# A transformer block with two mixture-of-experts layers: a new opening sequence, moved steps and loads begun one stage ahead

## The edit

Loads: the first four of the ring buffers (`k.xin`), the four buffers of the answers (`k.yt`) and their semaphores now belong to the whole kernel. At the end of each front SyncE waits for GpSimd's sends and issues the loads of the first four pairs (8 DMAs) ahead of the barrier; `experts` loads the other four itself. At the end of `experts` SyncE waits for that stage's sends and issues the first four chunks of the answers, for the attention stage or for `combine`. The weights that the first front reads, and two buffers of the attention stage, lie in the same memory while it isn't otherwise used.

Combine: 16 chunks of 512 KB and 12 buffers in place of 8 pieces and four; a chunk is stored by itself.

First front: GpSimd's sends are in another order, VectorE's rewrites stand later in the step (the odd chunk's, which stood ahead of `hot`, behind `gates(m + 5)`), `tables` moves from step 8 to the end of step 7, and `tables_out` in step 8 from behind the second pass of `gates` to behind the first.

Attention stage: the steps -3 to 0 are written out as `opening`, on VectorE, ScalarE, TensorE and GpSimd. The residual, moments and scales of group 0 come in two halves, ScalarE runs one exponential ahead of all, the attentions of groups 0 and 1 follow each other with transposes of other groups inside, and the gating of group 0 comes behind both. Step 1 has an order of its own. In the other steps the odd chunk's rewrite moves behind `phi_k(a, 0)`, `phi_k(a, 1)`, `shifts_a` and `largest`. `tables`, `table` and `tables_out`, which stood in step 8, stand in step 7.

The core of the diff, in the order SyncE, GpSimd, VectorE, ScalarE, TensorE of `front`, then `experts` and `combine`:

```diff
         ys_v = ys_v.rearrange("(b p i) d -> p b i d", i=GT, p=P)
         xa = sb("xa", [P, TILES, D])
+        k.xin = sb("xin", [P, AHEAD, 2, ROW])
+        k.yt = sb("yt", [P, 4, CHUNK, 2 * D])
+        k.x_in = [[sem(f"x{n}_in{r}") for r in range(RING)] for n in range(2)]
+        k.y_in = [[sem(f"y{n}_in{r}") for r in range(4)] for n in range(2)]
...
+def load_x(nc, sp, k, n, xin, xs, first, pairs, free=None, turn=None):
+    _, at = nc.values_load_multi_w_load_instructions(
...
+        if free is not None:
+            sp.wait_ge(free[r], turn)
+        for t in range(2):
+            sp.dma_start(xin[r][:, t], slot_rows(xs)[:, ds(at[2 * q + t], 1)].rearrange(
+                "p j c -> p (j c)")).then_inc(k.x_in[n][r], 16)
+def load_y(sp, ys, c, buffer, done):
+    sp.dma_start(buffer, ys[:, c // 2, c % 2 * CHUNK:(c % 2 + 1) * CHUNK]).then_inc(done, 16)
...
-                    for c in range(CHUNKS):
-                        wait(sp, x2r, c - 3)
-                        sp.dma_start(yt[c % 4][:], ys[:, c // 2, c % 2 * CHUNK:(c % 2 + 1) * CHUNK]
-                                     ).then_inc(y_in[c % 4], 16)
+                    for c in range(4, CHUNKS):
+                        sp.wait_ge(x2r, c - 3)
+                        load_y(sp, ys, c, yt[:, c % 4], y_in[c % 4])
...
                     sp.dma_start(xs[ds(at_[e], P), :], xs[pad:pad + P, :]).then_inc(pads, 16)
                 sp.wait_ge(pads, 16 * E)
+                sp.wait_ge(sent1, 16 * TILES)
+                load_x(nc, sp, k, n, [k.xin[:, r] for r in range(AHEAD)], xs, 0, range(AHEAD))
...
                 if n == 0:
                     for g in range(GROUPS):
-                        first(g)
-                        second_choice(g)
+                        first(2 * g)
+                        if g >= 2:
+                            second_choice(2 * g - 1)
+                        first(2 * g + 1)
+                        second_choice(2 * g)
+                        if g in (0, GROUPS - 1):
+                            second_choice(2 * g + 1)
                 else:
-                    for s in range(-3, GROUPS):
-                        if 0 <= s + 1 < GROUPS:
+                    scales_a(0, 0)
+                    scales_a(0, 1)
+                    scales_a(1)
+                    scales(0)
+                    scales_a(2)
+                    scales(1)
+                    scales_a(3)
+                    for s in range(GROUPS):
+                        if 2 <= s + 1 < GROUPS:
                             scales(s + 1)
-                        first(s)
-                        if s + 3 < GROUPS:
+                        first(2 * s)
+                        first(2 * s + 1)
+                        if 3 < s + 3 < GROUPS:
                             scales_a(s + 3)
-                        second_choice(s)
+                        second_choice(2 * s)
+                        second_choice(2 * s + 1)
                 pool.wait_ge(sent1, 16 * TILES)
...
                     if s == GROUPS:
-                        tables()
-                    rewrite(2 * (s - 1))
+                        tables_out()
                     gates(m + 1)
                     outs(2 * (s - 1) - 1)
-                    if s == GROUPS:
-                        tables_out()
+                    rewrite(2 * (s - 1))
                     gates(m + 2)
-                    rewrite(2 * (s - 1) + 1)
+                    if s == 1:
+                        rewrite(1)
...
+                    if s == GROUPS - 1:
+                        tables()
                     gates(m + 5)
+                    if s > 1:
+                        rewrite(2 * (s - 1) + 1)
...
+                def features(a):
+                    phi_q(a, 0)
+                    phi_q(a, 1)
+                    shifts(a - 1)
+                    shifts_a(a + 1)
+                    phi_k(a, 0)
+                    phi_k(a, 1)
+                def choose(s):
+                    largest(s)
+                    indices(s)
+                    hot(s)
+                def opening():
+                    for h in range(2):
+                        residual(h)
+                        moments_a(0, h)
...
+                    phi_q(0, 0)
+                    phi_q(0, 1)
+                    shifts_a(1)
+                    phi_k(0, 0)
+                    phi_k(0, 1)
+                    residual(4)
...
+                    variances_a(2)
+                    features(1)
+                    residual(6)
+                    phi_k(1, 2)
+                    phi_k(1, 3)
+                    heads_only(1)
+                    residual(7)
+                    attended(1, 0)
+                    attended(1, 1)
+                    moments(1)
+                    variances(1)
+                    choose(0)
+                    moments_a(3)
+                    variances_a(3)
+                    sums(0)
+                    places(0)
+                    low(0)
+                    low(1)
...
+                    attending, gating = a < GROUPS, s < GROUPS
+                    if s == 1:
+                        features(a)
+                        rewrite(0)
                         phi_k(a, 2)
                         phi_k(a, 3)
                         heads_only(a)
-                    if gating:
-                        indices(s)
-                    if attending:
                         attended(a, 0)
                         attended(a, 1)
-                    if gating:
-                        hot(s)
...
+                    else:
+                        if attending:
+                            phi_q(a, 0)
+                            phi_q(a, 1)
+                            phi_k(a, 0)
+                            phi_k(a, 1)
+                        if s + 2 < GROUPS:
+                            shifts_a(s + 2)
+                        if gating:
+                            largest(s)
+                        rewrite(2 * (s - 1) + 1)
+                        if attending:
...
+                    if s == GROUPS - 1:
+                        tables()
...
+                    if s == GROUPS - 1:
+                        tables_out()
...
+                def features(a, c):
+                    exp_q(a, 0)
+                    exp_q(a, 1)
+                    exp_k(a, 0)
+                    exp_k(a, 1)
+                    (rows_a if a == 0 else rows)(c)
+                    exp_k(a, 2)
+                    exp_k(a, 3)
+                    (rows_a if a == 0 else rows)(c + 1)
+                def opening():
+                    act.activation(primed[:], k.minus1[:], ACT.Exp)
+                    for c in range(2):
...
-                    turning, attending, gating = (0 <= g < GROUPS for g in (s + 2, a, s))
-                    if attending:
+                    turning, attending, gating = (g < GROUPS for g in (s + 2, a, s))
+                    if s == 1:
+                        features(a, 2)
...
+                def attention(a, between=None, c=0):
+                    queries(a, 0)
+                    queries(a, 1)
+                    keys(a, 0)
+                    keys(a, 1)
+                    if between is None:
+                        gating_mm(a - 1)
...
+                    if between is not None:
+                        between(c)
+                    values_keys(a, 2)
+                    values_keys(a, 3)
+                    project(a)
+                    if between is not None:
+                        between(c + 1)
+                    attend(a, 0)
+                    attend(a, 1)
+                def opening():
+                    turn_a(0)
+                    turn_a(1)
+                    attention(0, turn_a, 2)
+                    attention(1, turn, 0)
+                    gating_mm(0)
+                    turn_a(4)
+                    turn_a(5)
+                    count(0)
...
+                    turning, attending, gating = (g < GROUPS for g in (s + 2, a, s))
+                    if s == 1:
+                        attention(a, turn, 2)
                         gating_mm(s)
...
+                    elif attending:
+                        attention(a)
+                    elif gating:
+                        gating_mm(s)
...
+                load_x(nc, sp, k, n, xin, xs, 2 * AHEAD, range(AHEAD, RING))
                 with sp.Fori(1, PAIRS // RING) as i:
-                    load(2 * RING * i, 32 * i)
+                    load_x(nc, sp, k, n, xin, xs, 2 * RING * i, range(RING), sent, 32 * i)
+                for r in range(RING):
+                    sp.wait_ge(sent[r], 32 * (PAIRS // RING))
+                for c in range(4):
+                    load_y(sp, ys_v, c, k.yt[:, c], k.y_in[n][c])
...
-        yt = [sb(f"c_yt{r}", [P, GT, 2 * D], ctx=ctx) for r in range(4)]
-        in_ready = [sem(f"c_in{r}") for r in range(GROUPS)]
+        yt = [k.yt[:, c] for c in range(4)]
+        yt += [sb(f"c_yt{r}", [P, CHUNK, 2 * D], ctx=ctx)[:] for r in range(8)]
```

(19 more changed lines are left out.)

236 lines of the change are left out of this document (128 added, 108 removed).

## What the kernel has to compute

```
x = x + 0.5 * ffn(layernorm(x))
x = x + attn(layernorm(x))
x = x + 0.5 * ffn(layernorm(x))        # the same weights again

ffn(xf):  scores = softmax(xf @ gate_w + gate_b)           # 16 experts
          top 2 scores of each token are the weights of its two experts
          y = sum over the 2: weight * ((silu(xf@w1+b1) * (xf@w3+b3)) @ w2 + b2)   # inner size 176
          z = (silu(xf@sw1+sb1) * (xf@sw3+sb3)) @ sw2 + sb2                        # inner size 352
          return y + z
attn(x):  q = elu(x@Wq+bq)+1;  k = elu(x@Wk+bk)+1;  v = x@Wv+bv      # 16 heads of 8
          kv = sum over tokens of k^T v, per head and per batch of 1024 tokens
          return (q @ kv) @ Wp + bp
```

## Where the time went without the edit

| What | Value |
|---|---|
| Runs of the kernel before | 976.7, 977.5 and 983.77 us; median 977.5 |
| The profiled execution | 985.87 us, of which the span of the trace is 984.1 |
| TensorE busy (matmul / weight load) | 805.0 / 716.1 us |
| VectorE, GpSimd, ScalarE busy | 581.4, 560.2, 469.6 us |
| TensorE's granted clock, mean | 0.916 of full speed |
| First matmul of the experts, first stage | 226.36 us |
| First answer tile used in the attention stage | 429.47 us |
| First matmul of the experts, second stage | 750.07 us |
| First sum in combine | 954.60 us |

### Profiler output for the unedited kernel

How to read it: one execution, slowest core, us unless ns; L and a number is a source line. 1 busy time by engine, 2 the same in 40 slices (tenths; PEclk the granted TensorE clock), 3 DMA queues, 4 the chain that set the end, 5 groups by cost and what they waited for, 6 DMA issues and landing times. The chain is left out here.

```text
span 984.1 us, 20397 instructions
## 1 busy us (share of the span) xinstructions
PE 805.0 (82%) x5348; PEld 716.1 (73%) x5349; DVE 581.4 (59%) x2144; ACT 469.6 (48%) x967; POOL 560.2 (57%) x584
## 2 busy tenths in 40 slices
PE   2899989977999999816788998999874999999910
PEld 2677777767999999804566886787654999999910
DVE  7677775644555555544566776766542555555536
ACT  3355654423555555415455665674312555555500
POOL 1476666752777777721167465754540777776730
PEclk9998997997999999957789999999886999999965
DMA  9921221132333333251022201110112333333349
GB/s 277 145 66 60 71 64 52 45 86 72 101 104 103 104 102 95 83 169 34 25 87 79 71 31 39 36 37 31 41 52 68 99 102 101 106 102 99 94 169 373
DMA packets 83816, 90.45 MB, mean 92 GB/s; under 512 B 20391, under 2 KB 69421, under 8 KB 82733
## 3 DMA queue, kind: packets, MB, share of 16 engines
q1 hardware_dynamic: 64046, 45.41, 17.9%
q0 software_dynamic: 17408, 35.95, 10.9%
q10 hardware_dynamic: 2304, 8.39, 2.1%
HBM read 47.45 MB, written 44.37 MB: 93 GB/s over the span
## 5 line engine op out<-in xcount | busy, mean ns | idle before, releaser
L1252 POOL DMA_INDIRECT ys<-e_y,e_x x288 | 275.8, 958 | 150.8 <-issue 87.4
L346 POOL DMA_INDIRECT xs<-f_xrow,f_slot x256 | 254.1, 993 | 137.9 <-issue 71.7
L1371 PE MATMUL e_py<-w,e_at 97*128 (+1 forms) x1152 | 152.1, 274 | 0.0
L1371 PEld LDWEIGHTS e_py<-w,e_at 97*128 97x128 f32 (+1 forms) x1152 | 139.9, 191 | 0.1
L1276 DVE TENSOR_TENSOR e_a<-e_pu,e_sil 128x352 f32<-128x352 f32 x144 | 75.6, 525 | 97.8 <-ACT e_sil L1302 97.8
L1283 DVE TENSOR_SCALAR e_y<-e_py,e_x 128x128 f32<-128x128 f32 x288 | 87.9, 347 | 57.9 <-PE e_py L1371 57.6
L1034 PEld LDWEIGHTS f_pz<-sw,f_gated 128*128 128x128 f32 (+1 forms) x768 | 102.6, 196 | 16.0 <-DVE f_gated L543 6.4
L1302 ACT ACTIVATE e_sil<-e_pu 128x352 f32<-128x352 f32 x144 | 66.7, 463 | 90.9 <-PE e_pu L1348 90.9
L849 ACT ACTIVATE f_sil<-f_phg,sb 128x512 f32<-128x512 f32 (+1 forms) x96 | 65.3, 684 | 92.2 <-PE f_phg L1020 87.6
L1034 PE MATMUL f_pz<-sw,f_gated 128*128 128x128 f32 (+1 forms) x768 | 104.1, 280 | 4.0 <-DVE xa L553 4.0
L1346 PE MATMUL e_pu<-w13h,e_xth 128*128 x288 | 107.3, 373 | 0.0
(11 more groups left out here) (166 smaller groups left out, 1347.2 us busy)
## 6 DMA issues: line engine op xcount, KB each, us to landing
e_x<-xs SPq DMA_DIRECT2D x288, 65.0 KB
f_yt<-ys SPq DMA_DIRECT2D x16, 512.0 KB, 4.8
c_yt<-ys SPq DMA_DIRECT2D x8, 1024.0 KB, 10.4
ys<-e_y,e_x POOLq DMA_INDIRECT x288, 2.3
xa<-in_attn_x ACTq DMA_DIRECT2D x8, 512.0 KB, 10.4
xs<-f_xrow,f_slot POOLq DMA_INDIRECT x256, 2.4
out<-xa ACTq DMA_DIRECT2D x8, 512.0 KB
f_raw<-in_ffn_w SPq DMA_DIRECT2D x32, 88.0 KB
```

What stands on the lines that cost most here:

```text
L346: pool.indirect_dma_start(xs, bass.IndirectOffsetOnAxis(slot[:, q, i:i + 1], 0), xrow[:, i, :], None).then_inc(done, 16)
L1252: pool.indirect_dma_start(ys, bass.IndirectOffsetOnAxis(xin[r][:, t, D:D + 1].bitcast(I32), 0), y[r][:, t, :], None).then_inc(sent[r], 16)
L1371: last = pe.matmul(p_y[r][:, t * D:(t + 1) * D], at[r][0:rows_, q], w2, start=c == 0, stop=c == 1, skip_group_check=True)
```

## On the chip

The kernel now needs 3.3% less time.

The changed kernel takes **948.3 us** (median; the runs lie between 947.1 and 949.1) against 980.6 for the kernel before beside it (976.7 to 985.4): a ratio of 0.9667, 95% interval 0.9613 to 0.9721. The forecast was 950. The profiled execution took 947.11 us, its span 945.3.

The account below looks back on a forecast made before the run. TensorE fills the experts' loop, which the change leaves alone, so savings had to lie in hand-overs, the attention stage's opening and the front stages' steps. The terms sum to -27.2 us from the 977.5 median: 950 us, range 938 to 966.

Parts of the forecast that it names:

- First front, +1.5 forecast: End of the first front stage: early loads outweigh earlier sends, experts' first transpose 1.5 us later, bounds -3 and +4.
- 3.3 of up to 5.5: First front: moved rewrites end VectorE's waits, bringing late slots up to 5.5 us earlier, of which 3.3 was taken.
- Answers, -0.9: Hand-over from experts to attention stage: answer loads issued ahead of the barrier bring the first tile 0.9 us earlier.
- Opening, -7.5: Opening of the attention stage: groups 0 to 2 start sooner, step 1 gives back 5 us; net -7.5, bounds -12 and +2.
- The sign that TensorE doesn't set the pace of the opening: Opening: the forecast called itself wrong if VectorE, and not TensorE, sets the pace there; no size given.
- Later steps, -7 and -1: Attention stage: moved odd rewrites shorten the attentions of groups 3 and 5, -7 us; early tables end a stall, -1.
- End of the attention stage, -10.6: Hand-over to second experts stage: padding done early, transpose 10.6 us sooner, bounds -12 and -7 (SyncE up to 3.6 behind VectorE).
- Combine, -1.7: Combine: streaming rate unchanged by smaller pieces, earlier start and shorter end save 1.7 us, bounds -4 and +1.
- Rival 1: Only hand-overs count: step 1 uses up the opening's gain, moved rewrites only move the wait; 965 us, chance 0.18.
- Rival 2: Slower: TensorE stays at the lower clock through the opening, up to 38 us more; 988 us, chance 0.03.
- Rival 3: Slower: each of combine's 16 added transfers pays its fixed 2.3 us alone, +37; 987 us, chance 0.02.
- Rival 4: Opening keeps its 12 us, nothing given back in step 1, other terms reach better ends; 938 us, chance 0.05.

Follow-up runs that it names:

- the second profile of before: The kernel before, run again unchanged to get a second profile: 980.3 us.
- the second profile of the changed kernel: The changed kernel, run again unchanged: 949.9 us (948.4 to 950.0).

## Review

### Why the prediction was right, and where it was not

The time, the sign and most places were right; the sizes erred both ways and partly cancelled. The forecast took 27.2 us from 977.5. The changed kernel is 32 us faster than a kernel before that takes 980 to 982 in a usual run. That 950 was met within 2 us is partly luck: a low base and a gain taken too small.

- **First front, +1.5 forecast.** It came 1.8 to 2.4 us earlier than in the second profile of before (5.2 to 5.8 than in the first). The price of the early loads was right in kind: six loads more at 0.51 us are 3.1 in the forecast, and with one pair instead of four the transpose comes 3.2 sooner, without any 1.9. The failed term is the time of the last send, 217.5 in the forecast and 211.2 measured. The chain to the transpose, 11.0 in the forecast, took 9.4: landing and reading 3.1 for 3.8, TensorE's start 0.7 for 1.4. I counted 36 sends behind the slots of group 6, from a first send at 174.04, in a profile whose first front was 3.4 us longer than the next one's. In the first profile of the changed kernel those slots no longer set that time:

```profile
100.92 2.21 POOL L386 DMA_INDIRECT xs<-f_xrow,f_slot  x1 [0.82 <-DVE f_slot L564]
...
163.83 0.32 DVE L564 CAST f_slot<-f_at 128x16 int32<-128x16 f32 x1
```

From this send on GpSimd's queue never stands idle for more than 0.31 us: 84 sends, 1.33 us each, up to the last one at 211.22. In the first profile of before it waited 2.6 to 3.1 us for the slots of each group from 2 to 6 (2.62 in the earlier trace rows). "3.3 of up to 5.5" for VectorE's waits can't be kept apart from the long front: 164.2 in place of 170.0 (second profile) for the slots of group 6 is 5.8, of which the old order takes back 3.2. The 5.5 itself was 4.1 for these slots, since the fourth wait, at 187.18, comes behind them.
- **Answers, -0.9.** Right: the run without early loads takes 0.9 us more there.
- **Opening, -7.5.** It gained 5.6 to 6 us in the first profile after, 4 in the second. Its parts: group 0 -1.2 (forecast -2.4), group 1 -11.1 (-9), group 2 +0.6 (-1), step 1 +5.6 given back (5); the four come to -6. One of the three causes named for the give-back is shown: the wait at rewrite(0) is 3.9 us, and moving it took 2.6 to 3.8 us from the stretch (and lost them later). The other two, the matmuls put behind or inside the attention and the late `choose`, were not tried. The sign that TensorE doesn't set the pace of the opening is seen in part: it stands idle for 10.6 of the 28.3 us between the queries of groups 1 and 2.
- **Later steps, -7 and -1.** The largest miss: 14 to 17 us measured. The odd rewrite alone is 7 to 9 us in the time of the whole, 9 to 12 in the profile, not 7. The steps with the two attentions were sized about right: from the queries of group 3 to those of 4, and of 5 to 6, together 8.8 to 9.4 us less, where the forecast counted 8.2 and took 7. The step that failed is the sum over two attentions only. From the queries of group 7 to the last sum 6.3 to 7.7 us are gone (two profiles of each kernel), where the forecast had 1. The rows are the first profiles before and after, then the odd rewrite back and the tables late:

```profile
657.08:736.37 79.29, 66.87 (x392) 55.94 (x390) 42.28 (x162) 30.19 (x53) 43.07 (x44) 0.89 0.13 41
633.87:706.66 72.79, 64.41 (x392) 53.73 (x390) 41.51 (x162) 30.22 (x53) 43.81 (x44) 0.95 0.20 57
644.17:719.30 75.13, 65.30 (x392) 54.56 (x390) 41.63 (x162) 30.23 (x53) 43.42 (x44) 0.93 0.19 55
639.98:713.91 73.93, 64.65 (x392) 54.09 (x390) 41.95 (x162) 30.23 (x53) 42.54 (x44) 0.93 0.14 44
```

The odd rewrite in its old place takes back 2.3 to 3.6 of them and late tables 1.1 to 2.4; what the rest is stays open. VectorE's waits at the odd rewrites of steps 7 and 8, the longest before and not counted either, have not gone: they were 3.57 and 3.63 us and are 1.48 and 4.96 in the changed kernel.

```profile
693.38 0.17 DVE L524 SCALAR_TENSOR_TENSOR f_xrow<-f_rec,f_wtop 128x4 f32<-128x4 f32 x1 [3.57 <-DMA xs<-f_xrow,f_slot]
718.83 0.17 DVE L524 SCALAR_TENSOR_TENSOR f_xrow<-f_rec,f_wtop 128x4 f32<-128x4 f32 x1 [3.63 <-DMA xs<-f_xrow,f_slot]
...
669.87 0.17 DVE L574 SCALAR_TENSOR_TENSOR f_xrow<-f_rec,f_wtop 128x4 f32<-128x4 f32 x1 [1.48 <-DMA xs<-f_xrow,f_slot]
693.86 0.17 DVE L574 SCALAR_TENSOR_TENSOR f_xrow<-f_rec,f_wtop 128x4 f32<-128x4 f32 x1 [4.96 <-DMA xs<-f_xrow,f_slot]
```

- **End of the attention stage, -10.6.** It was 9.3 to 11.5. SyncE ends 2.2 us behind VectorE's last work (708.8 against 706.7), within the 3.6 of the bound. The run with late tables shows that the tables are the gain.
- **Combine, -1.7.** It became 0.6 to 1.1 longer. The term "12.6 MB are 29.5 us, however they are cut" failed: cutting into halves costs 1.7 us, more than the 1.0 of the early start.
- **Rivals.** Rival 1 was half right in its reason (step 1 takes back most of the opening in the profile) and wrong on the moved rewrites. Rival 2: the clock was below full in all three attentions of the opening (0.89 in group 0's, 0.83 in group 1's, 0.85 in group 2's), but no lower than before: from the queries of group 0 to those of group 3 it is 0.87 and 0.86, where both profiles before have 0.83. Rival 3's mechanism exists at a twentieth of its price. Rival 4 did not come: step 1 gave back 5.6 us and more.

### What to carry to other kernels

A wait of one engine inside another engine's busy stretch can cost more than its length (here 3.4 and 5.1 us for 1.5 and 2.1), since TensorE's granted clock was lower in just these stretches: move such waits first, and then read the stretches behind, where the gain can be lost again. When a hand-over is moved earlier, look at the second transfer, not at the first: an early first load whose successors stay behind the barrier wins nothing. And a second profile of the unchanged kernel, cheap as it is, tells which of its oddities belong to the code and gives the base that a sum should be taken from.

### What the runs showed of the hardware that I had not expected

The same code, profiled twice, differs by 3.7 us between the queries of group 3 and those of group 7, with the same work and the same idle time of TensorE (1.4 to 1.7 us a stretch). The first two stretches of 30 us in the second profile of the changed kernel, and the third, which ran as in the first profile (30.0 us each there, at 1.00):

```profile
517.45:547.92 30.47, 28.81 (x183) 24.05 (x182) 23.05 (x102) 20.41 (x43) 19.42 (x19) 0.98 0.22 63
547.92:579.64 31.72, 30.06 (x184) 25.43 (x182) 23.36 (x103) 20.41 (x43) 19.79 (x19) 0.95 0.12 42
579.64:609.64 30.00, 28.34 (x184) 23.85 (x182) 23.41 (x103) 20.40 (x43) 19.66 (x19) 1.00 0.12 37
```

A mean of 0.95 over 31.7 us is about 3 us at the lower level (1.2 GHz) and costs 1.7. The other engines are as busy as elsewhere. I found no wait ahead of the fall, and what starts it stays open. It isn't pure chance: the four stretches up to the queries of group 7 take 30.5, 31.7, 30.0 and 31.0 us in this profile, and within 0.2 us the same in those with tables late, with 1 MB pieces and with one pair; 30.0, 30.0, 30.0 and 29.5 in the first, and the same with the old order of the first front. It hides gains of 2 to 3 us in the total, so the variants are best compared stage by stage, and over the whole of a stage.
